# Down projection of a fused transformer layer: order of loads, adds and block products where its two chunks begin

## The edit

Four edits of order; no product, sum, load or store is added or taken away.

- The last four pairs of a chunk's first columns are multiplied bank by bank, banks in the order 7, 0, 1, 2, 3, 4, 5, 6 (`LAST4`), instead of pair by pair. Banks are added and stored in that order, four of them ahead of the scaling of the first unit's weights, four behind its sums.
- The y blocks are loaded in another order: the first four pairs of all four blocks (part `g` = 0) ahead of the rest. In chunk 0 the scales `sdc` are issued after block product 2 of the last unit instead of after 3.
- Around the begin of chunk 0 VectorE joins the middle of the last gate/up unit ahead of scaling the first four pairs, and the loads of the `xd` tiles wait until the seventh pair is multiplied.
- In the units of the down projection the third block product goes ahead of the second (`D_ORDER`).

```diff
--- before.py
+++ after.py
@@ -130,12 +130,16 @@
         _last[_s] = _j
 
 
+LAST4 = (7, 0, 1, 2, 3, 4, 5, 6)
+
+
 def c_pair(c, j):
-    return 28 * c + j + 1
+    assert j < NPC[c] - 4
+    return 25 * c + j + 1
 
 
 def c_bank(c, tc):
-    return 28 * c + NPC[c] + tc
+    return 25 * c + NPC[c] - 4 + LAST4.index(tc) + 1
 
 
 def build_nc():
@@ -365,6 +369,7 @@
         FORM = {1: fx[0][:, :], 2: fx[1][:, :], 3: x_block(0), 4: x_block(3),
                 5: fx[2][:, :], 6: x_block(1), 7: x_block(2)}
         ORDER = (5, 2, 3, 4, 1, 6, 7)
+        D_ORDER = (5, 3, 2, 4, 1, 6, 7)
         BANK = {5: 0, 2: 1, 4: 2, 3: 3, 1: 4, 7: 5, 6: 6}
         BLOCK = ((2, 0), (1, 3))
         RAW = ((3, 6), (7, 4))
@@ -388,7 +393,7 @@
             return 16 * (p // NYT + 1)
 
         def dm_at(w, m):
-            return 7 * w + ORDER.index(m) + 1
+            return 7 * w + D_ORDER.index(m) + 1
 
         def d_operand(w, m):
             n = KC[w // 28 * 2 + w % 2] * 128
@@ -473,7 +478,7 @@
                         g.wait_ge(c_made, c_pair(c, 15 + c))
                         load_blocks(w, 1)
                     elif w == 28 * c + 1:
-                        g.wait_ge(c_made, 28 * c + NPC[c] + 7)
+                        g.wait_ge(c_made, c_bank(c, 6))
                         load_blocks(w, 1)
                     else:
                         g.wait_ge(dm_made, dm_at(w - 2, 3))
@@ -532,9 +537,10 @@
                     yt[p % NYT][:, :].rearrange("p (b t) -> p b t", t=512)
                 ).then_inc(y_out[p % NYT], 16)
 
-            def raw(c, i, m):
+            def raw(c, i, g, *ms):
                 p0, p1 = SUBS[2 * c + i]
-                for g, (a, b) in enumerate(((p0, p0 + 4), (p0 + 4, p1))):
+                a, b = (p0, p0 + 4) if g == 0 else (p0 + 4, p1)
+                for m in ms:
                     y.dma_start(
                         fy[i][m][:, (a - p0) * 512:(b - p0) * 512],
                         t_ysp[PLACE[m]][:, a * 512:b * 512]
@@ -550,20 +556,20 @@
             for p in (NPAIR - 3, NPAIR - 2):
                 y.wait_ge(y_out[p % NYT], y_spilled(p))
             y.wait_ge(gu_made, gu_at(NU - 1, 5))
-            raw(0, 0, 3)
+            raw(0, 0, 0, 3)
             y.wait_ge(gu_made, gu_at(NU - 1, 2))
-            raw(0, 0, 7)
+            y.wait_ge(prepped, 5 * NU)
+            y.dma_start(sdc[:, :], t_sdc[0]).then_inc(sdc_in, 16)
+            raw(0, 0, 0, 7)
             y.wait_ge(gu_made, gu_at(NU - 1, 3))
-            raw(0, 0, 6)
-            y.dma_start(sdc[:, :], t_sdc[0]).then_inc(sdc_in, 16)
+            raw(0, 0, 0, 6)
+            raw(0, 0, 1, 3, 7, 6)
             y.wait_ge(gu_made, gu_at(NU - 1, 1))
-            raw(0, 0, 4)
-            raw(0, 1, 3)
-            y.wait_ge(gu_made, gu_at(NU - 1, 6))
-            raw(0, 1, 6)
+            raw(0, 0, 0, 4)
+            raw(0, 0, 1, 4)
             y.wait_ge(gu_made, gu_at(NU - 1, 7))
-            raw(0, 1, 7)
-            raw(0, 1, 4)
+            raw(0, 1, 0, 3, 7, 6, 4)
+            raw(0, 1, 1, 3, 7, 6, 4)
             spill(NPAIR - 1)
             y.wait_ge(y_out[(NPAIR - 1) % NYT], y_spilled(NPAIR - 1))
 
@@ -588,17 +594,13 @@
                 if n == NV - 1:
                     y.dma_start(sdc[:, :], t_sdc[1]).then_inc(sdc_in, 16)
                     y.wait_ge(dm_made, dm_at(2 * n, 4))
-                    raw(1, 0, 3)
-                    raw(1, 0, 4)
+                    raw(1, 0, 0, 3, 4)
                     y.wait_ge(dm_made, dm_at(2 * n, 7))
-                    raw(1, 0, 6)
-                    raw(1, 0, 7)
-                    y.wait_ge(dm_made, dm_at(2 * n + 1, 4))
-                    raw(1, 1, 3)
-                    raw(1, 1, 4)
+                    raw(1, 0, 0, 6, 7)
+                    raw(1, 0, 1, 3, 4, 6, 7)
                     y.wait_ge(dm_made, dm_at(2 * n + 1, 7))
-                    raw(1, 1, 6)
-                    raw(1, 1, 7)
+                    raw(1, 1, 0, 3, 4, 6, 7)
+                    raw(1, 1, 1, 3, 4, 6, 7)
                 y.wait_ge(djoined, 6 * n + 6)
                 y.dma_start((t_xa, t_y)[c][2 + n % NV], dcc[:, :]
                             ).then_inc(dcc_io, 16)
@@ -896,22 +898,22 @@
                             stop=(k == 15))
                     ins.then_inc(gu_made, 1)
 
-            def pair_banks(c, j, banks, last=False):
-                i, k = j // 11, j % 11
+            def pair_banks(c, js, banks):
                 for tc in banks:
-                    for kt in range(2):
-                        o = SLOT[c][j] * 1024 + kt * 512 + tc // 2 * 128
-                        ins = t.matmul(
-                            bank(tc), dring[:, o:o + 128],
-                            fy[i][RAW[kt][tc % 2]][:, k * 512:k * 512 + 512],
-                            start=(j == 0 and kt == 0),
-                            stop=(last and kt == 1))
-                    if last:
-                        ins.then_inc(c_made, 1)
+                    for j in js:
+                        i, k = j // 11, j % 11
+                        for kt in range(2):
+                            o = SLOT[c][j] * 1024 + kt * 512 + tc // 2 * 128
+                            ins = t.matmul(
+                                bank(tc), dring[:, o:o + 128],
+                                fy[i][RAW[kt][tc % 2]][
+                                    :, k * 512:k * 512 + 512],
+                                start=(j == 0 and kt == 0),
+                                stop=(j == NPC[c] - 1 and kt == 1))
                 return ins
 
             for c in range(2):
-                for j in range(NPC[c]):
+                for j in range(NPC[c] - 4):
                     if j in (0, 4, 11, 15):
                         t.wait_ge(y_in[j // 11][j % 11 // 4], 64 * (c + 1))
                     t.wait_ge(c_scaled, 21 * c + j + 1)
@@ -922,25 +924,28 @@
                         else:
                             t.wait_ge(dsnapped, 3 * NV)
                             t.wait_ge(djoined, 6 * NV - 4)
-                        pair_banks(c, 0, (0, 1, 2, 3, 7))
+                        pair_banks(c, (0,), (0, 1, 2, 3, 7))
                     elif j == 1:
-                        pair_banks(c, 1, (0, 1, 2, 3, 7))
+                        pair_banks(c, (1,), (0, 1, 2, 3, 7))
                         if c == 0:
                             t.wait_ge(joined, 4 * NU)
                         else:
                             t.wait_ge(djoined, 6 * NV)
-                        pair_banks(c, 0, (4, 5, 6)).then_inc(c_made, 1)
-                        pair_banks(c, 1, (4, 5, 6)).then_inc(c_made, 1)
-                    elif j < NPC[c] - 1:
-                        pair_banks(c, j, every).then_inc(c_made, 1)
+                        pair_banks(c, (0,), (4, 5, 6)).then_inc(c_made, 1)
+                        pair_banks(c, (1,), (4, 5, 6)).then_inc(c_made, 1)
                     else:
-                        pair_banks(c, j, every, True)
+                        pair_banks(c, (j,), every).then_inc(c_made, 1)
+                t.wait_ge(c_scaled, 21 * c + NPC[c])
+                for tc in LAST4:
+                    pair_banks(c, range(NPC[c] - 4, NPC[c]), (tc,)
+                               ).then_inc(c_made, 1)
                 for w in range(28 * c, 28 * c + 28):
                     n, i = w // 2, w % 2
                     kc = KC[2 * c + i]
-                    for m in ORDER:
+                    for m in D_ORDER:
                         if i == 0 and n % NV == 0:
-                            t.wait_ge(c_added, 8 * c + BANK[m] + 1)
+                            t.wait_ge(c_added,
+                                      8 * c + LAST4.index(BANK[m]) + 1)
                         elif i == 0 and m == 5:
                             t.wait_ge(dsnapped, 3 * n - 2)
                         elif i == 0 and m == 2:
@@ -1325,6 +1330,13 @@
                 v.tensor_tensor(d_ends, ps[:, 2560:3584], d_ends, ALU.add
                                 ).then_inc(djoined, 1)
 
+            def add_first(c, banks):
+                for tc in banks:
+                    v.wait_ge(xd_io[tc], 32 * c + 16)
+                    v.wait_ge(c_made, c_bank(c, tc))
+                    v.tensor_tensor(xd[tc][:, :], bank(tc), xd[tc][:, :],
+                                    ALU.add).then_inc(c_added, 1)
+
             def first_columns(c, j0):
                 for j in range(j0, NPC[c]):
                     scale_pair(c, j)
@@ -1356,13 +1368,10 @@
                 form_y(c, 1, 1, 3, 4, ALU.add)
                 form_y(c, 1, 2, 6, 4, ALU.add)
                 form_y(c, 1, 5, 3, 7, ALU.add)
+                add_first(c, LAST4[0:4])
                 scale_blocks(28 * c)
-                for tc in range(NTC):
-                    v.wait_ge(xd_io[tc], 32 * c + 16)
-                    v.wait_ge(c_made, c_bank(c, tc))
-                    v.tensor_tensor(xd[tc][:, :], bank(tc), xd[tc][:, :],
-                                    ALU.add).then_inc(c_added, 1)
```

(10 more changed lines are left out.)

## The program it belongs to

```python
def _dequant(q, s):
    g = q.shape[0] // s.shape[0]
    scale_full = jnp.repeat(s, g, axis=0)
    return (q.astype(s.dtype) - ZERO) * scale_full      # ZERO = 8
...
    Wg = _dequant(gate_q, gate_s)      # 4096 x 11008
    Wu = _dequant(up_q, up_s)          # 4096 x 11008
    Wd = _dequant(down_q, down_s)      # 11008 x 4096
    g = jnp.einsum('bsh,hi->bsi', x, Wg)
    u = jnp.einsum('bsh,hi->bsi', x, Wu)
    return jnp.einsum('bsi,ih->bsh', jax.nn.silu(g) * u, Wd)
...
    xn = _layernorm(x, axis=-1)
    x = x + _L0_attn_ref(xn, Wq, Wk, Wv, Wo) + _L0_ffn_ref(xn, ...)
```

## The kernel as it stood

| what | before |
|---|---|
| median of 3 runs | 4396.4 us |
| the profiled execution: its own time | 4396.46 us |
| its span on the slowest core (core 4) | 4394.9 us |
| spans of the 8 cores | 4369.5 to 4394.9 us |
| granted TensorE clock of the cores (mean) | 0.989 (core 4) to 0.993 |
| TensorE busy | 4282.3 us, 97% of the span |
| VectorE busy | 3203.1 us, 73% |
| ScalarE busy | 609.0 us, 14% |
| chain that ended last | PE 95%, DMA 3%, DVE 1% |

### One profiled run, no edit

How to read it: one execution, slowest core, us unless ns; L and a number is a source line. 1 busy time by engine, 2 the same in 40 slices (tenths; PEclk the granted TensorE clock), 3 DMA queues, 4 the chain that set the end, 5 groups by cost and what they waited for, 6 DMA issues and landing times.

```text
span 4394.9 us, 55806 instructions; the slowest of 8 cores (4369.5 to 4394.9 us)
## 1 busy us (share of the span) xinstructions
PE 4282.3 (97%) x21574; PEld 2027.1 (46%) x21574; DVE 3203.1 (73%) x3195; ACT 609.0 (14%) x838; POOL 333.2 (8%) x635
## 2 busy tenths in 40 slices
PE   5999999999999999999999999999988999889999
PEld 4555555444444444444444444444433444334444
DVE  6677776111588888888888888888867888678887
ACT  5444443000010101010110101010100000000000
POOL 0000000000000000000000000000000000000000
PEclk8999999999999999999999999999999999999999
DMA  9544444877766565656656665656576666766765
GB/s 276 74 66 70 72 67 78 164 152 152 143 102 106 96 111 101 108 98 111 100 101 105 104 106 96 111 101 108 102 180 123 170 157 165 199 162 158 162 154 132
DMA packets 199219, 543.18 MB, mean 124 GB/s; under 512 B 53168, under 2 KB 75184, under 8 KB 190128
## 3 DMA queue, kind: packets, MB, share of 16 engines
q0 software_dynamic: 90864, 339.78, 48.3%
q1 hardware_dynamic: 86928, 161.25, 11.3%
q10 hardware_dynamic: 21168, 38.59, 3.4%
HBM read 798.01 MB, written 72.88 MB: 198 GB/s over the span
## 4 chain that ended last, share of the span: by engine, by line
PE 95%; DMA 3%; DVE 1%; ACT 0%; issue 0%; SPq 0%; ACTq 0%; POOL 0%; DVEq 0%; POOLq 0%
PE ps L891 47%; PE ps L968 20%; PE ps L682 10%; PE ps L837 9%; PE ps L904 3%; PE ps L727 2%; PE ps L703 2%; PE ps L747 1%; DMA fy<-ysp 1%; DMA xa<-xd 1%; DMA wr<-wvt 1%; DMA y<-xd 1%; DMA xst<-xs 1%; PE ps L665 0%; DMA sdc_sb<-sdc 0%; PE ps L634 0%
## 5 line engine op out<-in xcount | busy, mean ns | idle before, releaser
L1162 DVE SCALAR_TENSOR_TENSOR wr<-wr,su 128x4096 bf16<-128x4096 int16 x172 | 754.0, 4419 | 5.7 <-DMA wr<-gqt 3.5
L891 PE MATMUL ps<-xnt,w 128*128 128x512 bf16 x2752 | 608.0, 379 | 0.0
L891 PE MATMUL ps<-fx,wr 128*128 128x512 bf16 x2752 | 608.0, 379 | 0.0
L891 PE MATMUL ps<-xnt,wr 128*128 128x512 bf16 x2752 | 608.0, 379 | 0.0
L968 PE MATMUL ps<-fy,dr 128*128 128x512 bf16 x2408 | 534.7, 382 | 24.0 <-DVE dr L1290 23.3
L682 PE MATMUL ps<-xnt,wr 128*128 128x512 bf16 x2048 | 462.8, 379 | 0.0
L1513 ACT ACTIVATE snap<-ps 128x512 f32<-128x512 f32 x258 | 144.7, 595 | 2251.6 <-PE ps L891 1837.7
L1162 DVE SCALAR_TENSOR_TENSOR dr<-dr,sdu 128x1280 bf16<-128x1280 int16 (+1 forms) x196 | 341.7, 1791 | 115.7 <-DMA dr<-dut 115.6
L891 PEld LDWEIGHTS ps<-xnt,wr 128*128 128x128 bf16 x2752 | 269.3, 98 | 324.7
L891 PEld LDWEIGHTS ps<-fx,wr 128*128 128x128 bf16 x2752 | 269.3, 98 | 324.7
L891 PEld LDWEIGHTS ps<-xnt,w 128*128 128x128 bf16 x2752 | 269.3, 98 | 324.7
(11 more groups left out here) (81 smaller groups left out, 3422.2 us busy)
## 6 DMA issues: line engine op xcount, KB each, us to landing
wr<-gqt POOLq DMA_DIRECT2D x172, 512.0 KB, 11.5
wr<-uqt POOLq DMA_DIRECT2D x172, 512.0 KB, 10.3
dr<-dut POOLq DMA_DIRECT2D x84, 704.0 KB, 10.1
wr<-wqt POOLq DMA_DIRECT2D x64, 512.0 KB, 7.0
wr<-wot POOLq DMA_DIRECT2D x64, 512.0 KB, 9.1
dcc<-xa SPq DMA_DIRECT2D x28, 1024.0 KB, 11.0
xst<-xs SPq DMA_DIRECT2D x11, 2048.0 KB, 16.8
ysp<-yt SPq DMA_DIRECT2D x43, 512.0 KB, 17.2
```

Of the source, the lines that this page charges most:

```text
L891: ins = t.matmul(bank(BANK[m]), w[:, k * 128:(k + 1) * 128], x[:, k * 512:(k + 1) * 512], start=(k == 0), stop=(k == 15))
L1162: return v.scalar_tensor_tensor(w.rearrange("p (a c) -> p a c", c=c), w.bitcast(I16).rearrange("p (a c) -> p a c", c=c), -8.0, s.unsqueeze ...
```

## A guess before measuring

TensorE was taken as the bound, idle 54.3 us on the slowest core where the down projection's chunks begin. Savings of 6 (chunk 0) + 16 (first units) + 12 (chunk 1) = 34 us off 4396.4 gave about 4363 us, between 4350 and 4379.

## On the chip

The kernel needs nearly the same time, 0.48% less.

The kernel after took 4376.0 us (the middle of 4374.5 and 4377.4), against a median of 4396.4 before (of 4394.1, 4396.4 and 4398.0); the ratio is 0.9952, with a 95% interval of 0.9934 to 0.9969: 0.5% faster. Timed again later, the same comparison gave 0.9994 (0.9959 to 1.0030), with a median of 4404.2 us after and 4398.5 before; that ratio alone shows no gain. The time is that of the slowest of eight cores, and in some executions of either kernel the cores of one die run at a lower granted clock, so the text also gives a core mean: the mean span of the cores of every die whose granted clock (median of its four cores) was 0.985 or more.

A forecast was written before the change was run, and what follows sets the result against it.

The forecast's parts named there:

- TensorE is the bound and idles only where the chunks begin: Down projection, slowest core: TensorE idles 54.3 us in all, so no change of order there can give more than 1.2%.
- Chunk 0: Begin of chunk 0: joins go first, scales are requested earlier, y lands about 3273; of 13.8 us waiting, 6 us saved.
- Chunk 1: Begin of chunk 1: of 16.5 us waiting for y, 3 stay for VectorE's join, 1 to 2 may come; 12 saved.
- The first units: First down units: store waits (10.8, about 8 us) fall to about 1 each, others stay or grow 0.5; 16 us saved.
- In later units the weights are just in time: Later down units: the third product has its weights just in time, with no wait expected and no gain.
- the way to the other side: Later units: second product waits for differences, 1 to 2 us in 28 units, 28 to 56 us, near 4410; no own chance.

## Afterwards

### Why the prediction was right in direction and range, and too high in its gain

The prediction forecast 4363 us, 34 less than before, between 4350 and 4379. Measured were 4376.0, near the upper end, 20.4 less. Compared again, the ratio was 0.9994 with a median of 4404.2 us after and 4398.5 before; that the first time fell inside the range is in part luck. The core mean, the mean span of the cores of all dies (four cores each) with a granted clock of 0.985 or more, shows the gain both times.

The main cause: the edits at the begin of the two chunks (first parts of y ahead of the rest, scales earlier, join ahead of scaling, tile loads later) carry the whole gain. Alone they made the kernel 15.6 and 17.1 us faster in the core mean, timed twice (ratio 0.9965, interval 0.9941 to 0.9990, the second time), while the whole change made it 12.2 and 11.0 us faster. Before, TensorE waited at the first columns for VectorE's join (13.8 us on the slowest core, chunk 0) and for y (16.5 us, chunk 1); with these edits alone its waits there fell from 28.1 to 10.0 us in the mean of the cores, and all its waits from 40.5 to 24.0. The new order of block products alone cost 6.6 us (4388.5 against 4381.9). The bank-by-bank columns alone gave nothing in the core mean (4382.2 against 4381.9) and 5.7 us over the dies at a granted clock of 0.992 or more (4373.7 against 4379.4); on top of the edits at the begin they gave nothing there either (4365.3 us with and without them, against 4379.4 and 4379.5). The slowest core of the profiled executions gained 19.1 us. What each of the four edits at the begin is worth was not run.

Step by step:

- *TensorE is the bound and idles only where the chunks begin, so at most 1.2% can be had.* Right: its busy time stayed (4282.3 and 4281.3 us), its waits on core 4 fell by 18.5 us, the span by 19.1.
- *Chunk 0: the join moves ahead of the scaling, y lands about 3273, 6 us saved.* Right: the wait is 6.65 us, for y, and ended at 3270.9; 7.1 us saved.
- *Chunk 1: 16.5 us fall to 3 for the join and 1 to 2 at the fifth pair, 12 saved.* The mechanism was right, the size too high: 16.5 us became 8.5 in three waits, so 8.0 were saved. Left were 3.67 us, for y and not for the join, and 1.74 at the fifth pair. Not seen were 3.10 us ahead of the last four pairs: with each bank multiplied over four pairs, the weights of all four are wanted where before those of one were enough; with the edits at the begin alone, pair by pair, this core had no wait there. The bytes loaded were the same; with the parts that the first pairs read issued ahead, the first product started 12.8 us sooner after the last block product (16.5 less 3.7). The later loads of the tiles are not the reason here: before, they were issued some 5.5 us after the last block product (3820.1 us, against 3814.6), and after the change the first product began 3.7 us behind it. The Trainium skill, "DMA: Bandwidth & Descriptors", section "Queues, rings and completion order", has each DMA engine take descriptors in ring order. The trace agrees: from issue to landing the eight first parts took 20.6 us in the median instead of 30.9, the eight second parts 33.8 instead of 35.4.
- *The first units: the waits for the store (10.8 and 8 us) fall to about 1 each, the others stay or grow by 0.5, 16 us saved.* This is the step that failed. Here the fourth bank, added behind VectorE's sums, and the differences of weights were taken to cost the second product 0.5 us more each time. The block products of core 4 waited 24.0 us before and 20.6 after, so 3.4 us were saved. The waits for the store did go, even to nothing. Three things took their place: 2.64 and 4.74 us for the fourth bank at the second product (about 2 to 2.5 each were forecast); 5.26 us in the third half unit, where VectorE got the weights late, a wait that the kernel before has not and that the bank-by-bank columns alone bring too (5.26 us on core 1 of that run); and 7.96 us in seven later units. In the mean of the eight cores nothing was saved here: the block products waited 12.4 us before and 14.7 after, of which 8.1 were for the fourth bank.
- *In later units the weights are just in time.* Wrong for seven of the eight cores: their later units waited 0.4 to 8.0 us in one to seven waits, 2.4 us in the mean of the eight. It was the way to the other side that the prediction named, far below the 28 to 56 us that it gave. Four of the seven lines of TensorE in the later units of chunk 0, after the change, on core 4 (start, us, instruction, the wait before it in brackets):

```profile
3517.56 7.28 PE L973 MATMUL ps<-fy,dr 128*128 128x512 bf16 x33 [0.54 <-DVE dr L1295]
...
3582.09 7.28 PE L973 MATMUL ps<-fy,dr 128*128 128x512 bf16 x33 [0.91 <-DVE dr L1295]
...
3646.62 7.28 PE L973 MATMUL ps<-fy,dr 128*128 128x512 bf16 x33 [0.91 <-DVE dr L1295]
...
3746.62 7.28 PE L973 MATMUL ps<-fy,dr 128*128 128x512 bf16 x33 [1.88 <-DVE dr L1295]
```

Each is the second product of a pair of half units, waiting for VectorE's differences of weights. With the rest of the change and the old order of products these seven waits were down to one of 0.34 us: 5.6 us in two waits on differences were left on core 4, and the mean core waited 9.5 us in its block products instead of 14.7. With the swap alone, the earlier load that it allows did bring the scaled weights in time (6.1 us of waits on them went on core 1), but the differences became late in their place (3.7 to 18.6 us there, all in the first units of the chunks).
- *The size was read from the slowest core alone.* There the longest wait behind the store was 10.8 us, and on the other seven cores the longest wait for differences was 0.9 to 5.0 us. In the mean of the cores all waits fell by 12.3 us (40.5 to 28.2), and the core mean fell by 12.2. That the two agree so closely is partly luck: the core mean's standard error is 2.1 us, and the mean span of the eight cores in the two profiled executions fell by 10.7 us (4379.5 to 4368.8).

### What to carry to other kernels

Take the waits of all cores before sizing a gain: the slowest core's longest wait may be its own, and what it loses there the next slowest core does not. Where a burst of loads is needed in parts, issue for every operand the part that the first work reads, and only then the rest: at the begin of chunk 1 the first wait fell from 16.5 to 3.7 us. Together with the join put first, the scales earlier and the tile loads later it was worth 15.6 and 17.1 us here, more than the 12.2 and 11.0 with the two further edits. A product moved ahead of another must also have its operand ready earlier in every later unit; in a later unit of the kernel before, the differences were ready at 3752.7 us and the second product began at 3753.4. Such a margin of 0.7 us is none: with the swap in the whole change TensorE waited for differences in later units on seven cores of eight.

### What the runs showed of the hardware

A wait of TensorE can cost more than its length. After the wait of 5.26 us of the kernel after on core 4, 33 products took 10.22 us, and in undisturbed units 7.28 to 7.29: 2.9 us more. The windows around it (us; busy time of PE, PEld, DVE, ACT, POOL with counts; granted clock; DMA share; GB/s):

```profile
3381.80:3387.00 5.20, 0.00 (x0) 0.02 (x1) 5.10 (x5) 0.00 (x0) 0.00 (x0) 0.92 0.07 15
3387.00:3390.50 3.50, 3.49 (x9) 1.27 (x10) 3.40 (x4) 0.00 (x0) 0.00 (x0) 0.50 0.00 0
3390.50:3394.00 3.50, 3.50 (x12) 1.28 (x11) 3.50 (x2) 0.00 (x0) 0.53 (x1) 0.65 0.96 319
3394.00:3397.20 3.20, 3.20 (x16) 1.47 (x15) 3.09 (x2) 0.00 (x0) 0.00 (x0) 1.00 0.95 141
```

The granted clock was 0.50 for 3.5 us after the wait and 0.65 in the 3.5 us after that, then 1.00; 0.50 is the lower of its two levels, 1.2 GHz (the higher is 2.4), and 0.65 the mean of a stretch with both. The Trainium skill, "TensorE: Matmul & The Clock Gate", section "What's actually happening", has an idle array's clock gated to 1.2 GHz. The trace agrees with the level: 0.50 behind 5.2 us without a product. The price isn't fixed by the wait's length. A wait of 2.64 us stood at the same place of the program on core 4 and on core 0 (timelines; the brackets give the wait); on core 4 33 products followed in 7.28 us at a granted clock of 1.00, on core 0 32 in 8.97, with 0.53 in the first 2.3 us and 0.74 in the 2.5 us behind them:

```profile
3349.86 7.28 PE L973 MATMUL ps<-fy,dr 128*128 128x512 bf16 x33 [2.64 <-DVE xd L1337]
```

```profile
3351.23 8.97 PE L973 MATMUL ps<-fy,dr 128*128 128x512 bf16 x32 [2.64 <-DVE xd L1337]
```

That was not in the sum of the prediction, which counted waits at their length. In the comparison it nearly cancels, as both kernels have such waits: TensorE was busy for 4282.3 us before and 4281.3 after on the slowest core.
